# The last step of every fifth group of the attention's first pass: fetched by TensorE with a one-hot selector instead of by an indirect DMA

### What is the reference?

```python
row, col = edge_index[0] + loops, edge_index[1] + loops   # source, destination
q, k, v = x @ Wq, x @ Wk, x @ Wv                          # one row of 128 for each node
scores = einsum('ehd,ehd->eh', q[row], k[col]) / sqrt(D)  # 8 heads for each edge
alpha = softmax of scores over the edges of a destination
out = segment_sum(v[row] * alpha, col)
```

### What does the change do?

From the second body on, the last step of groups 4 and 9 of each body (20 steps in all) is not fetched by GpSimd. The source numbers of these steps are stored once to a small DRAM table. For each, a DMA spreads its 128 numbers over all partitions; VectorE compares them with the node numbers of the 25 windows, which are held in PSUM, in one operation of 128x3200 outputs (the selector); TensorE multiplies the selector's 25 blocks of 128x128 with the 256 columns of q and v in SBUF, in four portions of 6, 6, 6 and 7 blocks; ScalarE copies the 128x256 result into the ring. The selector stands behind the reduction of groups 3 and 8, and the four portions stand behind the turns of the four groups from there on. (The diff renames some semaphores too; `pairs_made` is `selectors_made`, `rounds` is `selected`, `sums_copied` is `selection_copied`.)

```diff
+EVERY = RING * U
+PICKS = 2 * (BODIES - 1)
+FIRST_PICK = UNROLL * U + EVERY - 1
...
+        pick_home = [scratch[:, i * NPAD:(i + 1) * NPAD] for i in range(2)]
+        pick_bank = [4 * BANK, 5 * BANK]
...
+        node_of_ps = ps[:, B6 + P:B6 + P + NW]
...
+        def picked_in(j, first):
+            return not first and j % RING == RING - 1
...
             for r in range(ROUNDS):
...
+                if r == AFTER_TABLES + 10:
+                    sp.wait_ge(sem("params_ready"), 5)
+                    sp.dma_start(pick_src[:, :], pick_src_rows[:, :]).then_inc(sem("table_stored"), 16)
+                    sp.wait_ge(sem("table_stored"), 16)
...
-            def park(k, j, first):
-                sp.wait_ge(sem(f"gathered{j % RING}"), all_gathered(0, k, j))
+            def park(k, j, first, last):
+                if not last and j % RING == RING - 2:
+                    n, place = (2 * k, 0) if j < RING else (2 * k + 1, 1)
+                    if not first:
+                        hold(sp, sem("selectors_made"), ROUNDS + n - 1, "sp")
+                    sp.dma_start(pick_row[:, place, :], pick_src[bass.DynSlice(n, 1), :].rearrange("a e -> (a e)").partition_broadcast(P)).then_inc(sem(f"pick_src_in{place}"), 16)
+                if picked_in(j, first):
+                    sp.wait_ge(sem("selection_copied"), ROUNDS + 2 * k - 1 + j // RING)
+                sp.wait_ge(sem(f"gathered{j % RING}"), attended(k, j))
...
-                    for u in range(U):
+                    for u in range(U - (phase == 0 and picked_in(j, first))):
...
+            step(v.tensor_copy(node_of_ps, node_of[:, :]))
+            settle()
...
+            def select_nodes(n, place, landed):
+                v.wait_ge(sem(f"pick_src_in{place}"), landed * 16)
+                v.tensor_tensor(pick_home[place].rearrange("p (b e) -> p b e", b=NW), pick_row[:, place, :].unsqueeze(1).to_broadcast([P, NW, P]),
+                                node_of_ps.unsqueeze(2).to_broadcast([P, NW, P]), ALU.is_equal).then_inc(sem("selectors_made"), 1)
...
+                if picked_in(j, first):
+                    v.wait_ge(sem("selection_copied"), ROUNDS + 2 * k - 1 + j // RING)
...
+                if j == RING - 2 and not first:
+                    v.wait_ge(sem("selected"), ROUNDS + 2 * k - 2)
+                    select_nodes(2 * k - 1, 1, k)
+                if j == UNROLL - 2 and not last:
+                    if not first:
+                        v.wait_ge(sem("selected"), ROUNDS + 2 * k - 1)
+                    select_nodes(2 * k, 0, k + 1)
...
-            def attend(k, j, first):
+            def attend(k, j, first, last):
                 stage_in(k, j, first, sem("a_prod"))
+                if j % RING == RING - 2 and not first:
+                    place = j // RING
+                    g = k * UNROLL + j + 1
+                    a.wait_ge(sem("selected"), ROUNDS + 2 * k - 1 + place)
+                    hold(a, sem("a_prod"), g + 1 - RING, "a")
+                    hold(a, sem(f"parked{RING - 1}"), (slot_uses(k, j + 1) - 1) * 16, "a")
+                    a.activation(gath[:, EVERY - 1, :], ps[:, pick_bank[place]:pick_bank[place] + 2 * D], ACT.Copy).then_inc(sem("selection_copied"), 1)
...
+            PICK_BLOCKS = {RING - 1: range(0, 6), 0: range(6, 12), 1: range(12, 18), 2: range(18, NW)}
+            def pick_nodes(n, place, blocks, first=False):
+                if blocks[0] == 0:
+                    pe.wait_ge(sem("selectors_made"), ROUNDS + n + 1)
+                    if not first:
+                        pe.wait_ge(sem("selection_copied"), ROUNDS + n - 1)
+                at = pick_bank[place]
+                for b in blocks:
+                    i = pe.matmul(ps[:, at:at + 2 * D], pick_home[place][:, b * P:(b + 1) * P], qkv3[:, b, 0:2 * D], start=b == 0, stop=b == NW - 1)
+                if blocks[-1] == NW - 1:
+                    i.then_inc(sem("selected"), 1)
...
+                if j < RING - 2 and not first:
+                    pick_nodes(2 * k - 2, 0, PICK_BLOCKS[j])
+                if RING - 1 <= j < UNROLL - 2 and not first:
+                    pick_nodes(2 * k - 1, 1, PICK_BLOCKS[j % RING])
+                if j == UNROLL - 1 and not last:
+                    pick_nodes(2 * k, 0, PICK_BLOCKS[j % RING], first)
```

More of the change, by code:

```diff
@@ L131, in gnn_kernel @@
         sums_rows = nc.dram_tensor("sums_rows", [ROUNDS * P, UW], U16, kind="Internal").ap()
+        pick_src = nc.dram_tensor("pick_src", [PICKS, P], F32, kind="Internal").ap()
         h3_rows = nc.dram_tensor("h3_rows", [NPAD, D], F32, kind="Internal").ap()
@@ L230, in gnn_kernel @@
         sums_row = sb("sums_row", [1, NU], I32)
+        pick_src_rows = sb("pick_src_rows", [PICKS, P])
+        pick_row = sb("pick_row", [P, 2, P])
+        node_of = sb("node_of", [P, NW])
         fine_idx = score[:, 0:FS].bitcast(F16).rearrange("p (s k) -> p s k", k=2)
@@ L241, in gnn_kernel @@
         assert FROM + NSH * PS // 2 <= LINE
+        pick_home = [scratch[:, i * NPAD:(i + 1) * NPAD] for i in range(2)]
+        pick_bank = [4 * BANK, 5 * BANK]
+        B6 = 6 * BANK
         gath_u16 = gath[:, :, :].rearrange("p a b -> p (a b)").bitcast(U16)
@@ L345, in over_groups, with over_attended, attended @@
                     halfway()
+        def over_attended(eng, body):
+            for j in range(UNROLL):
+                body(0, j, True, False)
+            with eng.Fori(1, BODIES - 1) as k:
+                for j in range(UNROLL):
+                    body(k, j, False, False)
+            for j in range(UNROLL):
+                body(BODIES - 1, j, False, True)
+        def picked_in(j, first):
+            return not first and j % RING == RING - 1
+        def attended(k, j):
+            if j % RING < RING - 1:
+                return all_gathered(0, k, j)
+            if isinstance(k, int) and k == 0:
+                return slot_uses(k, j) * 16 * U
+            return slot_uses(k, j) * 16 * (U - 1) + 2 * 16
         def odd_groups(k, j):
@@ L358, in all_gathered @@
         def all_gathered(phase, k, j):
-            return (slot_uses(k, j) + phase * (NG // RING)) * 16 * U
+            per_use, before = (U, 0) if phase == 0 or j % RING < RING - 1 else (U, -16 * PICKS)
+            return (slot_uses(k, j) + phase * (NG // RING)) * 16 * per_use + before
         def load_indices(eng, dst_in, src_in, done, cleared=None):
@@ L375, in gnn_kernel @@
         FIRST_LOADS = INDEX_LOADS + 16 * 2
-        CONSTS = 19
+        CONSTS = 20
         def sort_tiles(eng, half, body):
@@ L477, in _ @@
             for r in range(ROUNDS):
-                sp.wait_ge(sem("sums_copied"), r + 1)
+                sp.wait_ge(sem("selection_copied"), r + 1)
                 sp.dma_start(sums_rows[r * P:(r + 1) * P, :], stage_u16[r % STAGES_U]).then_inc(sem(f"sums_stored{r % STAGES_U}"), 16)
+                if r == AFTER_TABLES + 10:
+                    sp.wait_ge(sem("params_ready"), 5)
+                    sp.dma_start(pick_src[:, :], pick_src_rows[:, :]).then_inc(sem("table_stored"), 16)
+                    sp.wait_ge(sem("table_stored"), 16)
                 w, past = divmod(r - 1 - LATEST, WROUNDS)
@@ L485, in _ @@
             store_rows(qv_rows, qkv3, sem("qv_out"), 0, 2 * D)
-            def park(k, j, first):
-                sp.wait_ge(sem(f"gathered{j % RING}"), all_gathered(0, k, j))
+            def park(k, j, first, last):
[7 more added lines that the diff above has]
+                sp.wait_ge(sem(f"gathered{j % RING}"), attended(k, j))
                 sp.dma_start(v_park[bass.DynSlice((k * UNROLL + j) * P, P), :].rearrange("p (u f) -> p u f", u=U),
                              ring[j % RING]).then_inc(sem(f"parked{j % RING}"), 16)
-            over_groups(sp, park)
+            over_attended(sp, park)
             for j in range(RING):
@@ L574, in _ @@
             pool.iota(tile_id, [[P, NC5]], base=0, channel_multiplier=1, **imp).then_inc(sem("consts"), 1)
+            pool.iota(node_of[:, :], [[P, NW]], base=0, channel_multiplier=1, **imp).then_inc(sem("consts"), 1)
             pool.iota(window_no[:, :], [[1, NW]], base=0, channel_multiplier=0, **imp).then_inc(sem("consts"), 1)
@@ L578, in gather, with body @@
             def gather(phase, table, width, free_sem, parked=False):
-                def body(k, j, first):
+                def body(k, j, first, last):
                     g = k * UNROLL + j
@@ L593, in body @@
                                                 ).then_inc(sem(f"gathered{j % RING}"), 16)
-                over_groups(pool, body)
+                over_attended(pool, body)
             def sort_edges():
@@ L649, in _ @@
             pool.wait_ge(sem("step_tables"), 4)
-            pool.wait_ge(sem("table_stored"), 5 * 16)
+            pool.wait_ge(sem("table_stored"), 6 * 16)
             gather(0, qv_rows, 2 * D, sem("a_prod"), parked=True)
@@ L659, in by_node @@
```

(37 more changed lines are left out.)

### Where does the old version spend its time?

How to read it: one execution, slowest core, us unless ns; L and a number is a source line. 1 busy time by engine, 2 the same in 40 slices (tenths; PEclk the granted TensorE clock), 3 DMA queues, 4 the chain that set the end, 5 groups by cost and what they waited for, 6 DMA issues and landing times.

```text
span 2169.2 us, 32334 instructions
## 1 busy us (share of the span) xinstructions
PE 1361.1 (63%) x8095; PEld 1147.3 (53%) x8096; DVE 1189.8 (55%) x2886; ACT 515.1 (24%) x1010; POOL 942.8 (43%) x964
## 2 busy tenths in 40 slices
PE   4554899986566666666528877589944444344445
PEld 2333788876454454545427764589933333333333
DVE  5755788856554444444588896687742233332234
ACT  1233333334111111111104875300011111111112
POOL 1000000003777777777806510100057777777773
PEclk9555899997655555555558998899955555555556
DMA  3112555523555555555514861024434333333332
GB/s 87 65 50 83 172 165 171 167 66 119 147 157 158 159 156 155 156 158 157 153 32 124 254 178 46 1 76 143 128 105 106 104 105 106 105 101 106 106 105 65
DMA packets 283027, 260.23 MB, mean 120 GB/s; under 512 B 34018, under 2 KB 260662, under 8 KB 282678
## 3 DMA queue, kind: packets, MB, share of 16 engines
q1 hardware_dynamic: 245846, 168.61, 25.6%
q0 software_dynamic: 37088, 90.44, 16.5%
HBM read 188.77 MB, written 70.15 MB: 119 GB/s over the span
## 4 chain that ended last, share of the span: by engine, by line
POOL 19%; PE 15%; issue 8%; DVE 7%; ACT 1%; POOLq 0%; DMA 0%; DVEq 0%; ACTq 0%
POOL gath L591 19%; PE ps L1965 5%; PE ps L1726 5%; DVE scratch L1192 1%; PE ps L1739 1%; PE ps L1944 1%; PE ps L1937 1%; DVE stat L698 1%; DVE qkv L417 0%; DVE key L1183 0%; PE ps L1928 0%; PE ps L1612 0%; DVE score L1192 0%; PE ps L1656 0%; DVE mv L701 0%
## 5 line engine op out<-in xcount | busy, mean ns | idle before, releaser
L591 POOL DMA_INDIRECT gath<-qv_rows,idx_stage x440 | 425.2, 966 | 641.0 <-DMA qv_rows<-qkv 507.3
L591 POOL DMA_INDIRECT gath<-h_rows,idx_stage x440 | 419.2, 953 | 357.9 <-DMA h_rows<-h 224.1
L1726 PE MATMUL ps<-onehot,gath 128*128 128x128 f32 x880 | 227.8, 441 | 329.3 <-DVE onehot L720 220.5
L1726 PEld LDWEIGHTS ps<-onehot,gath 128*128 128x128 f32 x880 | 195.9, 328 | 361.8 <-issue 361.8
L1394 DVE TENSOR_TENSOR gath<-gath 128x512 f32<-128x512 f32 x110 | 77.3, 702 | 389.1 <-DMA gath<-h_rows,idx_stage 389.1
L1875 PE MATMUL ps<-qkv,hT 128*128 x880 | 221.6, 432 | 83.8 <-ACT hT L1510 83.5
L720 DVE TENSOR_SCALAR onehot<-iota_node,dloc 128x128 f32<-128x128 f32 x1124 | 251.9, 295 | 19.3 <-PE ps L1726 17.0
L1875 PEld LDWEIGHTS ps<-qkv,hT 128*128 128x128 f32 x880 | 191.1, 320 | 124.7 <-issue 124.4
L1161 DVE TENSOR_TENSOR hT<-ps,gath 128x512 f32<-128x512 f32 x110 | 76.1, 692 | 270.6 <-issue 203.3
L1612 PE MATMUL ps<-ident,onehot 128*128 128x128 f32 x444 | 120.7, 426 | 125.8 <-DVE onehot L720 125.8
L1487 ACT ACTIVATE qkv<-ps 128x800 uint16 x152 | 127.2, 837 | 266.7 <-PE ps L1805 266.7
(11 more groups left out here) (295 smaller groups left out, 1702.0 us busy)
## 6 DMA issues: line engine op xcount, KB each, us to landing
gath<-sums_rows SPq DMA_DIRECT2D x200, 200.0 KB, 2.9
sums_rows<-qkv SPq DMA_DIRECT2D x152, 200.0 KB, 1.9
v_park<-gath SPq DMA_DIRECT2D x110, 256.0 KB, 3.2
gath<-v_park SPq DMA_DIRECT2D x110, 256.0 KB, 3.9
gath<-in_edge_attr SPq DMA_DIRECT2D x440, 64.0 KB
gath<-qv_rows,idx_stage POOLq DMA_INDIRECT x440
gath<-h_rows,idx_stage POOLq DMA_INDIRECT x440
qv_rows<-qkv SPq DMA_DIRECT2D x5, 640.0 KB, 3.5
```

What stands on the lines that cost most here:

```text
L591: pool.indirect_dma_start(gath[:, i, 0:width], None, table[:, :], bass.IndirectOffsetOnAxis(ap=idx_stage[:, j // RING, i:i + 1], axis=0)). ...
L1726: i = pe.matmul(acc[:, bass.DynSlice(at[u], P)], m if by_feature else o, o if by_feature else m, start=False, stop=False, skip_group_check ...
```

### What were the times without the change?

| what | value |
|---|---|
| median of 3 executions | 2188.61 us |
| the profiled execution: its time / its span | 2171.2 us / 2169.2 us |
| first pass of the attention | about 515 to 1078 us of the span |
| 110 us of it (730 to 840): TensorE / VectorE / ScalarE / GpSimd busy | 69.73 / 47.56 / 14.01 / 83.19 us |
| granted TensorE clock in these 110 us | 0.50 |
| reduction of a group's products on VectorE (110 of them) | 686 ns each |
| granted clock over the whole span | 0.67 |

### What was expected?

The prediction took a new VectorE-TensorE chain as the bound: about 26.5 us per five groups against GpSimd's 25.0, 30 us more over 20 rounds, trimmed to 24 us more for uncertainty. Predicted 2212 us, range 2172 to 2245.

### Did it help?

The edit hardly moved the run time (-0.32%).

The changed kernel takes 2179.98 us (median, 2173.92 to 2186.52), the kernel before 2187.05 us in the same 20 rounds: ratio 0.9968, 95% interval 0.9955 to 0.9981. It is about 7 us faster. I had forecast 2212 us.

A forecast was written before the change was run, and what follows sets the result against it.

The forecast's parts named there:

- GpSimd sets the pace before: Where the change acts: GpSimd's fetches are the bound, about 1.25 us each, 25.0 us for five groups (20 fetches).
- Taking 20 fetches away: On GpSimd: 20 of 440 fetches gone at 1.25 us each, 25 us less if GpSimd still bounds.
- new chain: VectorE and TensorE wait on each other through selector, one-hots, picks, k products, product and reduction; 24.9 us per five groups.
- The chain takes 24.9 us at full clock: Chain sum for five groups, about 26.5 us with the clock's fall, against GpSimd's 25.0; over 20 rounds 30 us more.
- the turns at full clock: On TensorE: four turns, 1.1 us each at half clock, about 0.7 at full, 3.0 us in the chain.
- the picks: On TensorE: 25 multiplications of twice the columns, based on 0.23 us per 128x128, 11.4 us for five groups.
- handing over between TensorE's instructions: On TensorE: handing over adds 0.5 us to the chain of five groups.
- VectorE's part: Product 0.7, reduction 0.7, selector about 3.5, four one-hots 0.9 and handing over 0.6 us: 6.4 us.
- The k products: On TensorE: four groups of k products take 3.6 us of the chain.
- The selector, 3.48 us: On VectorE: about 3.5 us for 3200 columns, said to be scaled from 0.69 us for 512.
- TensorE idles about 4 us behind each selector: During VectorE's 6.4 us TensorE idles about 4 us; its clock falls in most rounds, costing some 2 us of picks.
- The way to the other side: Chain shorter, clock high, GpSimd still sets the pace with 19 fetches a round: about 2164 us; faster-by-over-0.5% chance 0.25.

### Why was the prediction wrong?

The main cause of the measured outcome: the 20 fetches taken from GpSimd did free it 24.9 us earlier (last fetch at 1048.62 us instead of 1073.51), but the end of the pass is set by VectorE and TensorE, which now follow the last fetch by 29.0 us instead of 3.0. Of these 26 us about 11 are a chain through the selector that is just as long as the fetches (23.90 against 23.82 us for five groups) and can't make up a late start, and about 15 are one-hots held up by two GpSimd additions that used to fall behind the pass. 9.6 us come back because those additions no longer hold up the operation behind the pass: -24.9 + 11.3 + 14.7 - 9.6 = -8.5 us at its end. The time fell by 7 us, from 2187 to 2180, where 2212 had been forecast. The 14.7 and the 9.6 us are shown by leaving the additions out of either kernel; with both the additions out and the selector moved behind the next one-hots, the last product began 6.3 us behind the last fetch instead of 29.0.

- GpSimd sets the pace before, at about 1.25 us a fetch: right, five groups took 25.1 us. Taking 20 fetches away is worth 25 us to GpSimd: right.
- There is a new chain, selector, one-hots, turn, four portions of picks and k products, product, reduction, next selector, and it sets VectorE's pace: right; one round in the timeline closes without a gap.
- The chain takes 24.9 us at full clock, with the cold clock about 26.5 us: this is the step that failed. It takes 23.89 us. The rows of one round give the terms: the turns at full clock add 0.44 us each, 1.8 instead of 3.0 us for four; the picks would take 10.8 instead of 11.4 us, as a multiplication with 256 columns took 0.43 us and had been counted as two of 0.23 us; no time is lost in handing over between TensorE's instructions (0.5 us had been counted); VectorE's part is 6.0 instead of 6.4 us. The k products were nearly right (3.7 for 3.6). The selector, 3.48 us, met its 3.5 by luck: the forecast named 0.69 us for 512 columns as its source, and scaled to 3200 columns that is 4.3 us. The sum of many short terms, most too large, was 2.6 us (11%) too long, where 1.5 us (6%) decided whether the chain lay above GpSimd's 25 us.
- TensorE idles about 4 us behind each selector, the clock falls, and that costs some 2 us: right in kind. The granted clock was down for about 3 us of a round; the first portion of picks took 3.91 instead of 2.76 us and the turn ahead of it about 0.5 us more, 1.6 us in all. That is in the 23.89 us.
- The way to the other side was that GpSimd still sets the pace and 25 us are saved, about 2164 us. Its first half came about (five groups take 23.90 us with the picks and 23.91 us without them), its second did not. At equal pace a late consumer stays late. VectorE's one-time work on segments and slots leaves it behind at the end of the first body; before, it made this up with five groups in 19.2 us, and now they take 24.5 us. With the picks left out the groups from 25 to 105 begin 15.5 to 16 us earlier than in the changed kernel. So the right size for the chain, 23.9 us, would have led the forecast to about 2164 us, 16 us below the measured time. Two errors worked against each other, a chain summed too long and costs that were not in the forecast; that it missed by only 32 us is in part luck.
- Not in the prediction at all: what GpSimd does when it is free earlier. It goes on to two additions of 6.43 and 6.92 us, and four one-hots took 13.73 us beside them. With the additions left out the last product came 14.1 us earlier, and the time was 2151.8 us, against 2177.9 us for the kernel before on that chip; the kernel before gained 10.2 us from the same edit.

The two profiled spans alone would mislead: 2169.2 us before and 2174.7 us after. The fourth layer's pass, which the change doesn't touch, took 552.1 us in the one and 568.1 us in the other, because 37 of its fetches took 0.5 us more. The execution of the kernel before that was profiled took 2171.2 us, below all 20 timed ones (2180.4 to 2194.7). Up to the first fetch of that pass the changed kernel is 11.4 us ahead, 8.6 of them at the end of the attention's first pass; where the other 2.8 arise was not traced. On the chip where few fetches were stretched, an estimate of what the change is worth there is 12 us: 15.9 us without the additions in either kernel, less the 3.9 by which they hold up the changed kernel more (14.1 us at its last product, 10.2 us in the time of the kernel before). Why the measured medians show 7 us and not 11 or 12 isn't settled. Stretched fetches that meet the changed kernel more often than the kernel before would do it; a repeat of the changed kernel, ratio 0.9972, showed them again, but no kernel without the change was profiled on that chip.

### What carries over to other kernels?

When work is moved off the engine that sets the pace, compare the new chain with the pace left over, and also with what it needs to catch up: a chain equal to the pace costs nothing in the middle and everything that was late at the start. Then look at what the relieved engine does next, and whether that collides with the engine that still works. An order change alone, the selector behind the next one-hots, moved the start of the last five groups 9 us forward and left nothing out, but at the first fetch of the fourth layer's pass only 5.4 us of the gain were left. And when two profiled executions differ in a stage that no edit touches, compare the marks ahead of that stage, on one chip where possible.

### What did the runs show of the hardware?

Additions on GpSimd of 128x3200 float32 numbers from SBUF held up VectorE's comparisons of 128x128 with both sides in SBUF almost entirely: four took 13.73 us, 14.32 us, 13.50 us and 11.91 us in four profiles beside additions of 13.35 us together, and 0.86 us without. VectorE's product with one side in PSUM (0.69 us) and its reduction (0.69 us) beside the same additions were as fast as ever. The Trainium skill, "SBUF — State Buffer", section "SBUF: two separate sides", has this as a pair of SBUF ports shared by VectorE and GpSimd, an exclusive lock held for a whole instruction, which VectorE needs in a 2-port mode or with two inputs from SBUF. The trace agrees in that the comparisons waited out both additions and the product with a side in PSUM did not; it doesn't show which mode the comparisons ran in.

The selector, with its node numbers in PSUM, didn't hold up GpSimd's fetches: beside its 3.48 us they took 0.95 us each, as elsewhere (37 fetches that lay wholly within a selector, 0.942 to 0.949 us).

In the fourth layer's pass a fetch took 1.45 us instead of 0.94 where VectorE's product of two SBUF tensors had begun 0.06 us ahead of it. First the changed kernel, then the kernel before, where the fetch began 0.02 us ahead of the product and took 0.94 us:

```profile
1638.63 0.69 DVE L1458 TENSOR_TENSOR gath<-gath 128x512 f32<-128x512 f32 x1 [3.37 <-DMA gath<-h_rows,idx_stage]
1638.69 1.45 POOL L637 DMA_INDIRECT gath<-h_rows,idx_stage  x1 [0.30 <-issue]
```

```profile
1639.53 0.94 POOL L591 DMA_INDIRECT gath<-h_rows,idx_stage  x1 [0.30 <-issue]
1639.55 0.71 DVE L1394 TENSOR_TENSOR gath<-gath 128x512 f32<-128x512 f32 x1 [3.50 <-DMA gath<-h_rows,idx_stage]
```

In the changed kernel's profile all 37 stretched fetches began 0.046 to 0.116 us behind the start of such a product, and all 32 that began less than that behind one, up to 0.044 us, were not stretched. Less than 0.1 us between two engines decides over 0.5 us. What sets it from chip to chip was not tried.
